# The value product of an attention kernel with its moving operand 128 columns wide instead of nine

**Profiler page.** How to read it: one execution, slowest core, us unless ns; L and a number is a source line. 1 busy time by engine, 2 the same in 40 slices (tenths; PEclk the granted TensorE clock), 3 DMA queues, 4 the chain that set the end, 5 groups by cost and what they waited for, 6 DMA issues and landing times.

```text
span 252.5 us, 4745 instructions
## 1 busy us (share of the span) xinstructions
PE 241.5 (96%) x1647; PEld 215.0 (85%) x1647; DVE 111.5 (44%) x394; ACT 69.0 (27%) x127; POOL 55.5 (22%) x74
## 2 busy tenths in 40 slices
PE   8889999999999999999999999998998999999983
PEld 8557888888888888888888888997896999999982
DVE  3993423335433428326336444423841334333535
ACT  3313122213232223232123232204521333233300
POOL 2660000006000005700000700500561233343310
PEclk9975555555555555555555555558999999999998
DMA  7010000399999800100000110525339888993025
GB/s 208 4 34 9 3 0 0 98 189 191 183 157 288 275 6 1 53 11 3 0 0 0 34 33 3 149 91 158 139 105 310 255 292 244 296 291 105 31 93 169
DMA packets 28695, 28.47 MB, mean 113 GB/s; under 512 B 2224, under 2 KB 24368, under 8 KB 28672
## 3 DMA queue, kind: packets, MB, share of 16 engines
q1 hardware_dynamic: 27344, 25.26, 39.9%
q0 software_dynamic: 1184, 2.45, 2.8%
q10 hardware_dynamic: 144, 0.46, 0.5%
HBM read 18.98 MB, written 8.78 MB: 110 GB/s over the span
## 4 chain that ended last, share of the span: by engine, by line
PE 85%; DVE 6%; DMA 4%; issue 2%; POOL 1%; SPq 0%; ACT 0%; POOLq 0%; DVEq 0%
PE banks L690 15%; PE banks L515 11%; PE banks L513 11%; PE banks L446 10%; PE banks L511 10%; PE banks L723 7%; PE banks L472 6%; PE banks L439 5%; PE banks L522 3%; PE banks L565 2%; DMA y_all<-results 2%; PE banks L538 1%; DVE tokens L1091 1%; PE banks L479 1%; DMA tokens<-in_x 1%
## 5 line engine op out<-in xcount | busy, mean ns | idle before, releaser
L690 PE MATMUL banks<-xst,w_up 128*128 128x128 f32 x368 | 45.5, 277 | 1.6 <-issue 1.0
L690 PEld LDWEIGHTS banks<-xst,w_up 128*128 128x128 f32 x368 | 43.2, 193 | 2.9 <-issue 2.9
L806 ACT ACTIVATE probs<-banks 128x768 f32<-128x768 f32 x32 | 25.9, 810 | 58.0 <-PE banks L479 58.0
L513 PE MATMUL banks<-v_nat,probs 128*128 128x9 f32 x128 | 36.8, 362 | 0.0
L515 PE MATMUL banks<-v_nat,probs 128*128 128x9 f32 x128 | 36.8, 362 | 0.0
L511 PEld LDWEIGHTS banks<-v_nat,probs 128*128 128x128 f32 x128 | 34.5, 330 | 1.3
L515 PEld LDWEIGHTS banks<-v_nat,probs 128*128 128x128 f32 x128 | 35.0, 333 | 0.0
L513 PEld LDWEIGHTS banks<-v_nat,probs 128*128 128x128 f32 x128 | 35.0, 333 | 0.0
L511 PE MATMUL banks<-v_nat,probs 128*128 128x9 f32 x128 | 34.7, 345 | 0.0
L446 PE MATMUL banks<-cb 128*128 128x256 bf16 x128 | 32.8, 402 | 0.3 <-ACT qk_t L796 0.3
L1394 DVE TENSOR_TENSOR hid<-silu,banks 128x512 f32<-128x512 f32 x23 | 15.8, 687 | 29.7 <-PE banks L690 29.7
(11 more groups left out here) (136 smaller groups left out, 299.3 us busy)
## 6 DMA issues: line engine op xcount, KB each, us to landing
w_up<-in_up SPq DMA_DIRECT2D x23, 512.0 KB, 4.5
slots<-pads SPq DMA_DIRECT2D x8, 524.0 KB, 12.3
w_down<-in_L_ffn_w SPq DMA_DIRECT2D x8, 256.0 KB, 4.9
xs<-slots SPq DMA_DIRECT2D x23, 65.5 KB, 3.7
results<-zeros SPq DMA_DIRECT2D x1, 1024.0 KB, 8.4
y_all<-results SPq DMA_DIRECT2D x4, 256.0 KB, 3.9
k_in<-in_ctx SPq DMA_DIRECT2D x4, 128.0 KB, 3.0
token_no<-in_every_token SPq DMA_DIRECT2D x1, 512.0 KB, 6.2
```

Of the source, the lines that this page charges most:

```text
L513: nc.tensor.matmul(out_h[:, 1], p[:, P:SEQ], own[:, 0], start=True, stop=False, skip_group_check=True)
L690: last = nc.tensor.matmul(ps[:, j * P:(j + 1) * P], w_up[t % UP_BUFFERS][:, m * FFN + j * P:m * FFN + (j + 1) * P], xst[t % 2][:], start=T ...
L806: nc.scalar.activation(probs[g % 2][half][:], s2[half][:, :, 0:SCORE_COLS], ACT.Exp)\
```

**Timings so far.**

- median of 3 runs: 254.67 us (254.18 to 255.8)
- the profiled execution: 254.32 us, span of its instructions 252.5 us
- busy: PE, PEld, DVE, ACT, POOL: 241.5, 215.0, 111.5, 69.0, 55.5 us
- mean granted TensorE clock: 0.686
- three lines of `values`, PE busy: 34.7, 36.8, 36.8 us

**Reference program.**

```
x = x + attention(layernorm(x), ctx, ctx)     # 16 heads of 8 features, causal, ALiBi bias
x = x + moe_ffn(layernorm(x))                 # 8 experts, the best 2 of each token, width 512

attention: scores = q @ k.T / sqrt(8) + bias;  p = softmax(scores);  out = p @ v
moe_ffn:   probs = softmax(x @ gate_w + gate_b); the best two, their weights made to sum to 1
           out = sum over the two of weight * ((silu(x @ w1[e]) * (x @ w3[e])) @ w2[e])
```

**Patch.** Wider operands, and the columns behind them.

`values` reads 128 columns of `v_nat` from the head's own first column on, instead of nine, and writes 128 columns of PSUM. The nine columns at the front are the head's own; what stands behind them is the product with the heads that follow, and is overwritten when those heads' own products come (each block starts its sum anew). `v_nat` gets 119 columns more at its end for the last heads, and the memset that sets the ones fills the whole tile. The two blocks of queries stand 192 columns apart in the bank instead of 72. The number and order of instructions on TensorE, and the waits, stay as they are; on GpSimd each of the two memsets is now waited for.

```diff
+MOVING = P
+VALUE_COLS = (HEADS - 1) * VCOLS + MOVING
+OUT_COLS = SEQ // 4 * 3
...
-        v_nat = [sb(f"v_nat{i}", [P, TPB, HEADS, VCOLS]) for i in range(2)]
+        v_nat = [sb(f"v_nat{i}", [P, TPB, VALUE_COLS]) for i in range(2)]
...
-        heads_out = pv[:, 0:TPB * HALF * VCOLS].rearrange("p (t h c) -> p t h c", t=TPB, c=VCOLS)
+        sums_out = pv[:, 0:TPB * OUT_COLS].rearrange("p (t c) -> p t c", t=TPB)
+        heads_out = sums_out[:, :, 0:HALF * VCOLS].rearrange("p t (h c) -> p t h c", c=VCOLS)
...
-                    own, p = v_nat[b % 2][:, :, h, :], probs[g % 2][half][:, j]
-                    out_h = heads_out[:, :, h % HALF, :]
+                    at, to = h * VCOLS, h % HALF * VCOLS
+                    own, p = v_nat[b % 2][:, :, at:at + MOVING], probs[g % 2][half][:, j]
+                    out_h = sums_out[:, :, to:to + MOVING]
...
-                    last = nc.gpsimd.tensor_tensor(v_nat[b % 2][:, t, :, 0:HEAD_DIM], src,
-                                                   none(HEADS), ALU.add)
+                    heads = v_nat[b % 2][:, t, 0:HEADS * VCOLS].rearrange("p (h c) -> p h c",
+                                                                          c=VCOLS)
+                    last = nc.gpsimd.tensor_tensor(heads[:, :, 0:HEAD_DIM], src, none(HEADS),
+                                                   ALU.add)
...
-                nc.gpsimd.memset(own[:, :, :, HEAD_DIM:VCOLS], 1.0)
+                link(nc.gpsimd.memset(own[:], 1.0))
```

**After the run.** Change in run time: -18.4%.

The changed kernel takes 208.13 us (median of 4 runs, 206.56 to 208.83), where the kernel before took 254.46 in the runs beside it: a ratio of 0.816, 95% interval 0.811 to 0.822. The forecast was 202 us, in a range of 192 to 236. The profiled execution took 208.83 us, with a span of 207.0 and a mean granted clock of 0.951.

The account below looks back on a forecast made before the run. TensorE at half clock was taken to bound the attention stage. The expert part starting 54.2 us earlier, less 1.5 for a low clock, gives 52.7 off 254.32: 201.6, said as 202 us, range 192 to 236.

Parts of the forecast that it names:

- What bounds the stage: Attention stage: nothing but TensorE bounds it, busy 147.50 of 147.50 us at a granted clock of 0.50.
- The price of the width: Value products: streaming 128 columns instead of nine at half clock costs 0 to 8.6 us; nothing was taken.
- The clock: Attention stage: wide value products lift the clock to full at 26 us, and it stays up; chance 0.73.
- The rule weighed against it: Attention stage: the gate follows how busy TensorE recently was, so widening would give nothing, 254.3 us.
- The rival that the clock falls back within the stage: Attention stage: TensorE's waits for VectorE drop the clock for half the stage, 228 to 230 us; chance 0.12.
- The group: Attention stage: one group of heads takes 5.30 us at full clock instead of 9.54.
- the term that was too small: Attention stage: TensorE hardly waits for VectorE; 3 us in all allowed, for groups with routing steps.
- the chain: VectorE within a group: maxima to split take 1.53 us, covered by TensorE's work with 0.3 us to spare.
- What is late next: Behind attention: ranks end at 100.7, slots are turned 15.7 us later at 116.4, TensorE waits some 7 us.
- The low clock of the opening: Expert part's opening: the clock is low again after the slots' wait, costing 1.5 us.

Follow-up runs that it names:

- e10: Changed kernel with nine columns streamed, plus zeros in the prologue and before the expert part, VectorE's sums later, GpSimd's keys later: 255.43 us, ratio 1.006 to the kernel before.
- e3: Changed kernel, but VectorE's row maxima of the second 128 queries are taken over only half of the keys: 203.52 us.
- e6: Changed kernel with VectorE's sums of a finished sequence moved after the next sequence's first split: 204.39 us.
- e1: Changed kernel's layout and memsets, but only nine columns streamed: 254.39 us, ratio 0.996 to the kernel before.
- e2: Changed kernel with 128 columns for the first sequence only, nine from group 4 on: 240.32 us, ratio 0.944.
- e7: Changed kernel with GpSimd's preparation of the next keys waiting until VectorE has divided the heads: 205.98 us.
- e11: The changed kernel unedited, run once more on one chip: 205.89 us, ratio 0.812 to the kernel before.
- e4: Changed kernel with 120 instead of 30 products of zeros between attention and the expert part: 204.34 us.
- e5: Changed kernel with 64 instead of 128 columns streamed in the value products: 228.1 to 255.6 us in four runs.

**Why the prediction was right.**

**What bounds the stage: right.** TensorE at half clock bound it, and the time went when the clock rose.

**The price of the width: right, and better founded now.** I took nothing, between 0 and 8.6 us. At half clock 0.213 (128) against 0.214 (nine), at full clock 0.111 against 0.111 (e10). That it is the weight load beside each product that hides the columns, the prediction's reason, fits this but was not tested.

**The clock: right.** The rise was put at 26 and came near 26.4, full to the end of the stage. That it came so close is luck: in e3 the rise came near 23.6, and in e6, whose TensorE has the same products up to there, near 21.4, ahead of the first value products at 21.80. So the rise does not always wait for the wide products, as I took it. e6's page:

```profile
PEclk9995899999999999999999967999999999999999
```

That the width decides whether the stage runs at full clock is shown by e1, that it must be kept up by e2 and e10. The rule weighed against it, that the clock follows how busy the engine is (the Trainium skill, "TensorE: Matmul & The Clock Gate", Part 1), is not borne out here for nine columns, by what this profile counts as busy: in e10 the clock fell with TensorE busy 3.75 of 3.75 us. The rival that the clock falls back within the stage did not come: it held through waits of up to 1.55 us.

**The group: right.** 5.30 forecast, 5.34 measured.

**VectorE: the term that was too small.** I allowed 3 us for its delays; they are 7.96. The step that failed is the chain, which I worked out for a group in the middle of a sequence. It leaves out what stands at a sequence's end: the division, the residual and the sums come between two maxima, 45.03 to 47.97 in the first sequence, while TensorE waits 1.50 us for the maxima behind them:

```profile
45.03 0.25 DVE L1160 RECIPROCAL r_den<-o_nat 128x16 f32<-128x16 f32 x1 [0.31 <-ACT o_nat L843]
...
47.82 0.15 DVE L1078 TENSOR_SCALAR veps<-stats 128x2 f32<-128x2 f32 x1
47.89 0.41 DVE L1130 TENSOR_REDUCE neg_max<-banks 128x2 f32<-128x256 f32 x1
48.23 0.67 DVE L1132 TENSOR_REDUCE neg_max<-banks 128x2 f32<-128x512 f32 x1
```

```profile
49.00 0.60 PE L450 MATMUL banks<-cb 128*128 128x256 bf16 x4 [1.50 <-issue]
```

The three ends make 3.7 us, of which e6 leaves 0.5. The other 4.2 stand elsewhere: 1.9 at three places of 0.65 in the first group of a sequence, where the transposes that I counted as cover behind the value products are missing and VectorE has the next queries to prepare besides; and 2.3 in the groups with routing steps, for which alone the 3 us would have done.

At the ends two operations are longer than in the trace of before because GpSimd's key work now falls on them (e7). In the changed kernel, and then before, where both operations had begun ahead of it:

```profile
45.19 0.73 POOL L957 TENSOR_TENSOR tokens<-k_in,zeros 128x256 fp32r<-128x256 f32 x1 [27.82 <-PE banks L443]
45.88 0.78 POOL L959 TENSOR_TENSOR tokens<-k_in,zeros 128x256 fp32r<-128x256 f32 x1
```

```profile
57.84 0.29 DVE L1154 TENSOR_TENSOR attn<-o_nat,r_den 128x128 f32<-128x128 f32 x1
58.16 0.29 DVE L1163 TENSOR_TENSOR x_mid<-attn,tokens 128x128 f32<-128x128 f32 x1
58.22 0.82 POOL L952 TENSOR_TENSOR tokens<-k_in,zeros 128x256 fp32r<-128x256 f32 x1 [40.86 <-PE banks L439]
```

This contention is a price that no row of before could carry into the sum: there the division had ended at 58.13 and the residual begun at 58.16 when GpSimd's keys came at 58.22. The Trainium skill, "SBUF — State Buffer" (SBUF: two separate sides), states that VectorE operations with two inputs from SBUF and GpSimd operations that read SBUF share a port pair, which the one that starts first holds for the whole of its instruction. The trace agrees: 0.75 and 0.71 where GpSimd had started first, 0.29 without it.

**What is late next: right in kind.** TensorE waits 5.12 us for the first slots, where some 7 were forecast. The ranks' lines, and SyncE's issue of the slots' load:

```profile
108.39 0.19 PE L556 MATMUL banks<-chosen,ones_b 128*128 128x16 bf16 x2
108.44 0.38 PE L450 MATMUL banks<-cb 128*128 128x256 bf16 x2
```

```profile
120.27 5.13 SPq L396 DMA_DIRECT2D xs<-slots  x5
```

From the end of the ranks (108.44) to the turned slots (122.23) it takes 13.8 us, not 15.7. Up to the issue of the load it is the same, 11.8 against 11.7 before (154.94 to 166.60): those steps the clock does not shorten, as forecast. From the issue to the transpose it takes 1.96 us against 4.04, because before the transpose stood behind TensorE's products of zeros; so 15.7 held some 2 us of TensorE's own. The ranks are done at 108.44 instead of 100.7: 5 us are VectorE's, 0.4 the later rise, and some 2.3 TensorE's work, which is longer than forecast (80.84 from 26.5 on against 78.6 from 26; one group's ratio stood for the whole stage, and where the rest comes from I did not break down). Less the 1.9, the slots are turned at 122.2 instead of 116.4.

**The low clock of the opening: half its size.** 1.5 us was taken off; the piece from the first slots to the first down product takes 10.22 us against 7.26 before (170.64 to 177.90), 3.0 us more. I let the clock come back soon after the first tile's up products; it came back at 132.2, at the end of the second tile's, and TensorE had waits in between. How long it takes differs from run to run: the same piece took 8.54 us in e11, and 6.81 in e4, where the clock never fell.

The two sizes, 5.8 us in the time of the slots and 1.5 in the opening, make 7.3 us, and with the profiled execution at 208.83 that is the distance of 7.2 from 201.6.

**What to carry to other kernels.**

A stage in which TensorE is busy throughout at a granted 0.50 may have much to give (a group took 9.54 us at 0.50 and 5.34 at 1.00 here), and the profile's clock column says so before any instruction is counted; look then at how many columns its products stream. In this kernel a float32 product of 128 columns cost what one of nine cost, so widening a narrow moving operand, with results that are overwritten later, bought the clock. Widening for the first sequence alone did not keep it (e2), and 64 columns did not give it reliably (e5). When a stage becomes twice as fast, work out the chains of the other engines at the places where the loop is not regular, such as the end of a sequence, and the latency from memory behind the stage. Small edits should run beside the kernel they start from: its median moved by 2 us here, as much as some of them gained.

**What the runs showed of the hardware that was not expected.**

- 64 columns gave 228.1 to 255.6 us in four runs of the same kernel, where nine and 128 columns repeat within 2% on one chip (e1 251.3 to 255.5, the changed kernel 206.6 to 208.8).
- The moment of the clock's rise differs between runs of nearly the same program (21.4 us in e6, 23.6 in e3, 26.4 in the changed kernel), and with it the time: by the group's 9.54 and 5.34, as an estimate, 5 us at half instead of full clock cost some 2.2 us.
- At full clock a float32 instruction of nine columns takes 0.111 us, the same as one of 128.
